# Plain fp32 products in place of split ones: 41 of 64 expert steps, and the values, keys and outputs of a linear layer

### What is the reference?

```python
x = x + nin(softmax(q k^T / sqrt(C)) v, Wp, bp)     # q, k, v of group_norm(x), one head of 128
t = tokens(x)
t = t + linear_attention(layer_norm(t))             # keys: softmax over tokens; 4 heads of 32
n = layer_norm(t); combine = top-2 of softmax(n @ router.T), normed to sum 1
for e in range(8):                                  # every expert on every token, all fp32
    h = gelu(n @ w1[e] + b1[e])
    t = t + combine[:, e:e+1] * (h @ w2[e] + b2[e])
```

### What does the change do?

The weighed tiles of 41 steps (`WHOLE`) are not split: one plain fp32 matmul takes them with the unsplit `w2_s`. The ring of weighed tiles grows from 4 to 6. The value products take the unsplit `h_f` and `wpv`, the keys and outputs the unsplit `uT`, `wqkv_s` and `m3`. The places of the last linear and routing work between the steps are changed.

```diff
-TAIL_AT = dict(m3=0, PV=1, o=2, st=3, OT=4, OTst=4, w0=10, w1=11, lg=12, u0=13, u1=16, lT=15, rA=16, kT=18, exp=19, rB=19, ks=19, z=16, p=19, rC=19, g=21, c=22)
-END_AT = dict(ctx=25, m2=27, m3=28, o=30, st=30, w0=35, w1=35, lg=37, lT=37, rA=37, exp=38, rB=37, rC=39, z=40, c=40)
-LAG, HELD = 5, 8
-POOL_AT = dict(n2=4, n1=9, nr=12, ab=18, n2e=30, nre=38)
+TAIL_AT = dict(m3=0, PV=1, o=2, st=5, OT=6, OTst=6, w0=12, w1=13, lg=14, u0=15, u1=19, lT=18, rA=19, kT=20, exp=21, rB=21, ks=21, z=19, p=22, rC=23, g=24, c=25)
+END_AT = dict(ctx=25, m2=27, m3=28, o=29, st=29, w0=34, w1=35, lg=36, lT=36, rA=36, exp=37, rB=36, rC=38, z=39, c=39)
+LAG, HELD, RING = 5, 8, 6
+POOL_AT = dict(n2=4, n1=9, nr=8, ab=18, n2e=30, nre=38)
+WHOLE = frozenset((2, 3, 4, 5, 6, 7, 8, 9, 10, 11, 12, 13, 14, 15, 16, 17, 18, 19, 20, 21, 22, 23, 24, 25, 26,
+                   27, 28, 29, 30, 31, 32, 33, 34, 37, 38, 39, 40, 42, 43, 44, 45))
+def splits_through(step):
+    return sum(t not in WHOLE for t in range(step + 1))
...
-        hs_ring = [m[:, n * BANK:(n + 1) * BANK] for m in (hs, h_f) for n in range(2)]
+        hs_ring = [m[:, n * BANK:(n + 1) * BANK] for m in (hs, h_f, hw) for n in range(2)]
...
+            def turn_u(place, n):                       # ScalarE
+                wait_filled(act, place, f"u{n}")
+                act.activation(half(uT, n), ps(place, f"u{n}"), ACT.Copy).then_inc(drained[place.bank(f"u{n}")], 1)
...
             def high(m, s):                             # ScalarE
+                if step in WHOLE:
+                    return
...
-                dve.wait_ge(e_hi, m * (2 * E) + s - 3)  # VectorE, weigh
-                wait_low(dve, m * (2 * E) + s - 4)
+                if before in WHOLE:                     # before = step - RING
+                    dve.wait_ge(e_y, before + 1)
...
             def lower(m, s):                            # VectorE
+                if step in WHOLE:
                     return
...
-                        last = product3(tile(dst, j), (tile(h_hi, i), tile(h_lo, i)), (wpv_hi[:, :], wpv_lo[:, :]))
+                        last = pe.matmul(tile(dst, j), tile(h_f, i), wpv[:, :], start=True, stop=True)
...
-                    whole(place, f"kT{n}", (l1k_hi[:, :], l1k_lo[:, :]), (half(uT_hi, n), half(uT_lo, n)))
+                    fill(place, f"kT{n}", pe.matmul(dst, wqkv_s[:, C:2 * C], half(uT, n), start=True, stop=True))
...
-                        last = product3(tile(dst, j), (tile(uT_hi, i), tile(uT_lo, i)), (m3_hi[:, :], m3_lo[:, :]))
+                        last = pe.matmul(tile(dst, j), tile(uT, i), m3[:, :], start=True, stop=True)
...
+                if step in WHOLE:                       # TensorE, outward
+                    pe.wait_ge(e_mul, step + 1)
+                    last = pe.matmul(dst, tile(w2_s, e), hs_ring[step % RING], start=False, stop=e == E - 1)
```

More of the change, by code:

```diff
@@ L75 @@
              + ROUTING["z"] + ROUTING["c"])
-TAIL_AT = dict(m3=0, PV=1, o=2, st=3, OT=4, OTst=4, w0=10, w1=11, lg=12, u0=13, u1=16, lT=15, rA=16, kT=18, exp=19, rB=19, ks=19, z=16, p=19, rC=19, g=21, c=22)
-END_AT = dict(ctx=25, m2=27, m3=28, o=30, st=30, w0=35, w1=35, lg=37, lT=37, rA=37, exp=38, rB=37, rC=39, z=40, c=40)
-LAG, HELD = 5, 8
-POOL_LOWS = ()
-POOL_AT = dict(n2=4, n1=9, nr=12, ab=18, n2e=30, nre=38)
-def lows_before(step, pooled):
-    return sum((s in POOL_LOWS) == pooled for s in range(step + 1))
+TAIL_AT = dict(m3=0, PV=1, o=2, st=5, OT=6, OTst=6, w0=12, w1=13, lg=14, u0=15, u1=19, lT=18, rA=19, kT=20, exp=21, rB=21, ks=21, z=19, p=22, rC=23, g=24, c=25)
[6 more added lines that the diff above has]
+    return sum(t not in WHOLE for t in range(step + 1))
 LINEAR_CHAIN, ROUTING_CHAIN = 5, 17
@@ L171, in conv_attention_moe @@
         l1qT = sb("l1qT", [C, C])
-        wq_hi, wq_lo, wk_hi, wk_lo, wpv_hi, wpv_lo, l1k_hi, l1k_lo, rt_hi, rt_lo = (
-            sb(n, [C, C], FP32R) for n in ("wq_hi", "wq_lo", "wk_hi", "wk_lo", "wpv_hi", "wpv_lo",
-                                           "l1k_hi", "l1k_lo", "rt_hi", "rt_lo"))
+        wpv = sb("wpv", [C, C])
+        wq_hi, wq_lo, wk_hi, wk_lo, rt_hi, rt_lo = (
+            sb(n, [C, C], FP32R) for n in ("wq_hi", "wq_lo", "wk_hi", "wk_lo",
+                                           "rt_hi", "rt_lo"))
         bout_row = sb("bout_row", [P, C])
@@ L182, in conv_attention_moe @@
                                       ("w1_hi", "w1_lo", "w2_hi", "w2_lo"))
+        w2_s = sb("w2_s", [C, E * C])
         h_f = sb("h_f", [C, T])
@@ L199, in conv_attention_moe @@
         u = sb("u", [P, TILES, C])
-        uT_hi, uT_lo = sb("uT_hi", [C, T], FP32R), sb("uT_lo", [C, T], FP32R)
+        uT = sb("uT", [C, T])
         p1 = sb("p1", [C, T])
@@ L204, in conv_attention_moe @@
         gT_s, ctx_s, m2T_s = (sb(n, [C, C]) for n in ("gT_s", "ctx_s", "m2T_s"))
-        m3_hi, m3_lo = sb("m3_hi", [C, C], FP32R), sb("m3_lo", [C, C], FP32R)
+        m3 = sb("m3", [C, C])
         wT_hi, wT_lo = sb("wT_hi", [C, B * T], FP32R), sb("wT_lo", [C, B * T], FP32R)
@@ L221, in conv_attention_moe @@
         comb = sb("comb", [P, 2, P])
-        gel, hs, out_s, z_in = (sb(n, [C, T]) for n in ("gel", "hs", "out_s", "z_in"))
+        gel, hs, hw, out_s, z_in = (sb(n, [C, T]) for n in ("gel", "hs", "hw", "out_s", "z_in"))
         cb_in = sb("cb_in", [P, HALVES, BANK], FP32R)
@@ L227, in conv_attention_moe @@
         wv_s, wp_s, wvT = gT_s, ctx_s, m2T_s
-        w1_raw, w2_raw = t1[:, :, :].rearrange("p a b -> p (a b)"), u[:, :, :].rearrange("p a b -> p (a b)")
+        w1_raw, w2_raw = t1[:, :, :].rearrange("p a b -> p (a b)"), w2_s[:, :]
         lgT = p1[0:E, :]
@@ L276, in conv_attention_moe @@
         qk_hi_made, v_hi_made, p_hi_made = sem("qk_hi_made"), sem("v_hi_made"), sem("p_hi_made")
-        u_hi_made, m3_hi_made, w_hi_made = sem("u_hi_made"), sem("m3_hi_made"), sem("w_hi_made")
+        w_hi_made = sem("w_hi_made")
         r_made = sem("r_made")
@@ L288, in conv_attention_moe @@
         share_first = [sem(f"share_first{e}") for e in range(1, QUAD)]
-        e_h, e_gelu, e_mul, e_hi, e_lo, e_lo_pool, e_y = (
-            sem(n) for n in ("e_h", "e_gelu", "e_mul", "e_hi", "e_lo", "e_lo_pool", "e_y"))
+        e_h, e_gelu, e_mul, e_hi, e_lo, e_y = (
+            sem(n) for n in ("e_h", "e_gelu", "e_mul", "e_hi", "e_lo", "e_y"))
         stored = [sem(f"stored{h}") for h in range(HALVES)]
@@ L308, in wait_low @@
         def wait_low(eng, step):
-            pooled = step in POOL_LOWS
-            eng.wait_ge(e_lo_pool if pooled else e_lo, lows_before(step, pooled))
+            eng.wait_ge(e_lo, splits_through(step))
         def first_batch(m):
@@ L624, in _ @@
                 batch(loop_place(b), b, b - 1, b - 2)
[L625 to L630, removed]
             norms = gathered(
@@ L640, in _ @@
             for step in range(B * 2 * E):
-                if step in POOL_LOWS:
-                    lower(step)
                 between_steps(norms, 0, step)
@@ L708, in turn_keys @@
                                    ).then_inc(drained[place.bank(unit)], 1)
-            def take_m3(place):
-                wait_filled(act, place, "m3")
-                act.activation(m3_hi[:, :], tile(ps(place, "m3"), 0), ACT.Copy).then_inc(m3_hi_made, 1)
             def take_logits(place):
@@ L735, in w_halves @@
                 return [wT_hi[:, bass.ds(lb * T + n * BANK, BANK)] for n in range(HALVES)]
-            uT_halves = [half(uT_hi, n) for n in range(HALVES)]
             def batch(place, b, la, lc):
@@ L748, in batch @@
                 project(place, "k1", k_hi, bk_c)
-                if lc is not None:
-                    take_m3(place)
                 project(place, "q1", q_hi, bqs_c)
@@ L782, in batch @@
                     for n in range(HALVES):
-                        turn_normed(place, "u", n, uT_halves, u_hi_made)
+                        turn_u(place, n)
                     softmax(b, 4)
@@ L814, in high @@
             def high(m, s):
-                act.wait_ge(e_mul, m * (2 * E) + s + 1)
-                if m * (2 * E) + s >= HELD:
+                step = m * (2 * E) + s
+                if step in WHOLE:
+                    return
+                act.wait_ge(e_mul, step + 1)
+                if step >= HELD:
                     act.wait_ge(e_y, m * (2 * E) + s + 1 - HELD)
-                act.activation(hs_hi[s % HELD], hs_ring[s % 4], ACT.Copy).then_inc(e_hi, 1)
+                act.activation(hs_hi[s % HELD], hs_ring[step % RING], ACT.Copy).then_inc(e_hi, 1)
             def experts(m, between):
@@ L833, in _ @@
             linear_and_routing = gathered(
-                (TAIL_AT["m3"], lambda: take_m3(TAIL)),
                 (TAIL_AT["PV"] + 3, lambda: take_o(TAIL, 1)),
                 *((TAIL_AT["w" + str(n)], lambda n=n: turn_normed(TAIL, "w", n, w_halves(lc), w_hi_made)) for n in range(2)),
-                *((TAIL_AT["u" + str(n)], lambda n=n: turn_normed(TAIL, "u", n, uT_halves, u_hi_made)) for n in range(2)),
```

(56 more changed lines are left out.)

### What did one profiled run look like?

The page is one execution under the profiler, slowest core; times in us unless marked ns, Lnnn a source line. Parts: engine busy times, 40 slices in busy tenths (PEclk is TensorE's granted clock), DMA queues, the critical chain, the costliest instruction groups (busy, mean ns, idle before and its releaser), DMA issues.

```text
span 356.8 us, 5541 instructions
## 1 busy us (share of the span) xinstructions
PE 313.8 (88%) x1686; PEld 259.8 (73%) x1686; DVE 274.2 (77%) x626; ACT 209.2 (59%) x368; POOL 108.3 (30%) x154
## 2 busy tenths in 40 slices
PE   3889979988989989699989989989969986969996
PEld 2778767966868878488778878767758864748884
DVE  4977466578586698876688977898988994679995
ACT  1437455556560675454358566578586762768883
POOL 3806700049102665400634200399400037000000
PEclk9998998999999999989999999999989996989999
DMA  6701000010000011000000127374501950229321
GB/s 177 245 1 61 0 3 0 0 62 0 0 2 1 2 59 61 2 11 0 0 0 0 59 82 239 161 310 153 211 0 53 365 199 0 68 79 400 133 64 59
DMA packets 12759, 29.61 MB, mean 83 GB/s; under 512 B 2192, under 2 KB 5952, under 8 KB 10816
## 3 DMA queue, kind: packets, MB, share of 16 engines
q1 hardware_dynamic: 11872, 29.00, 22.8%
q10 hardware_dynamic: 864, 0.33, 0.3%
HBM read 24.73 MB, written 4.59 MB: 82 GB/s over the span
## 4 chain that ended last, share of the span: by engine, by line
PE 51%; DVE 26%; ACT 9%; issue 7%; POOL 5%; DMA 1%; DVEq 1%; ACTq 0%; POOLq 0%
PE ring L1364 9%; PE ring L1366 8%; PE ring L1365 8%; PE scores L1364 5%; PE scores L1365 5%; PE scores L1366 5%; PE ring L1379 5%; DVE row_max L986 4%; DVE pT_lo L992 4%; POOL w_n L553 4%; ACT prob L673 3%; DVE lst L1022 2%; PE scores L1394 2%; ACT pT_hi L679 1%; DVE t L1011 1%
## 5 line engine op out<-in xcount | busy, mean ns | idle before, releaser
L811 ACT ACTIVATE gel<-scores,b_c 128x512 f32<-128x512 f32 x64 | 43.9, 686 | 25.6 <-PE scores L1366 25.2
L992 DVE TENSOR_TENSOR pT_lo<-ring,pT_hi 128x512 fp32r<-128x512 f32 x64 | 41.1, 682 | 20.1 <-ACT pT_hi L679 19.7
L673 ACT ACTIVATE prob<-scores,row_max 128x1024 f32<-128x1024 f32 x32 | 35.7, 1115 | 27.3 <-DVE row_max L986 27.3
L545 POOL TENSOR_SCALAR rstd<-lmv 128x8 f32<-128x8 f32 x8 | 1.8, 228 | 157.7 <-DVE lmv L1028 157.7
L986 DVE TENSOR_REDUCE row_max<-scores 128x1 f32<-128x1024 f32 x32 | 38.8, 1212 | 12.1 <-PE scores L1366 12.1
L1379 PE MATMUL ring<-ident,prob 128*128 128x128 f32 x256 | 36.2, 282 | 8.0 <-DVE pT_lo L992 2.2
L679 ACT ACTIVATE pT_hi<-ring 128x512 fp32r<-128x512 f32 x64 | 34.9, 596 | 8.2 <-PE ring L1379 8.2
L1379 PEld LDWEIGHTS ring<-ident,prob 128*128 128x128 f32 x256 | 29.2, 143 | 14.2 <-ACT prob L673 4.8
L1364 PE MATMUL scores<-k_both,q_hi 128*128 128x512 f32 x64 | 28.1, 439 | 1.0 <-DVE k_both L976 1.0
L1364 PE MATMUL scores<-wT_hi,w_hi 128*128 128x512 f32 x64 | 27.7, 433 | 0.0
L1366 PE MATMUL scores<-k_both,q_lo 128*128 128x512 f32 x64 | 26.0, 407 | 0.0
(11 more groups left out here) (280 smaller groups left out, 852.0 us busy)
## 6 DMA issues: line engine op xcount, KB each, us to landing
pT_hi<-scratch_s SPq DMA_DIRECT2D x8, 1024.0 KB, 5.6
prob<-scratch_s SPq DMA_DIRECT2D x4, 1024.0 KB, 7.1
k_both<-scratch_s SPq DMA_DIRECT2D x3, 1024.0 KB, 6.5
z_in<-scratch_z SPq DMA_DIRECT2D x8, 256.0 KB, 2.9
out_dram<-out_s SPq DMA_DIRECT2D x8, 256.0 KB, 2.1
xb<-in_x_dram SPq DMA_DIRECT2D x3, 512.0 KB, 3.3
scratch_z<-out_s SPq DMA_DIRECT2D x2, 512.0 KB, 3.2
k_both<-scratch_s SPq DMA_DIRECT2D x4, 256.0 KB, 5.1
```

What stands on the lines that cost most here:

```text
L673: act.activation(prob[:, i % 2, :], scores[:, 2 * (i % 2):2 * (i % 2) + 2, :].rearrange("p a t -> p (a t)"), ACT.Exp, bias=row_max[:, i:i ...
L811: act.activation(half(gel, s % 2), scores[:, s % 2, :], ACT.Gelu, bias=b1_c[:, s % E:s % E + 1]).then_inc(e_gelu, 1)
L992: dve.tensor_tensor(tile_group(pT_lo, n, i), as_tiles(ps(place, unit)), tile_group(pT_hi, n, i).bitcast(FP32), ALU.subtract).then_inc(drai ...
```

### What were the times without the change?

| | before |
|---|---|
| median of 3 runs | 357.57 us (357.35 to 357.59) |
| the profiled execution's own time | 358.52 us |
| its span in the trace | 356.8 us |
| TensorE matmul busy (PE) | 313.8 us (88%) |
| VectorE busy (DVE) | 274.2 us (77%) |
| ScalarE busy (ACT) | 209.2 us (59%) |
| GpSimd busy (POOL) | 108.3 us (30%) |
| chain that ended last | PE 51%, DVE 26%, ACT 9%, issue 7%, POOL 5% |
| mean granted TensorE clock | 0.967 |

### What happened to the run time?

New time over old: 0.9726, so faster.

The kernel takes 347.17 us (346.85 to 348.61), before 357.46 us in the same comparison: ratio 0.9726, 95% interval 0.9694 to 0.9758. It is faster by about 10 us. The prediction was 349.6 us. The execution that was traced took 358.52 us before, 1.1 us above the median, and 347.13 us after, so the two traces lie 11.4 us apart and the medians 10.3 us.

What follows compares the result with a forecast made beforehand. TensorE was taken to set the expert steps' time; attention alternates between row maxima, exponentials, turned probabilities and TensorE. About 4 us net gained in the expert stage plus 4 us in attention made 8 us, so 349.6 us; range 343 to 357 us.

Steps and rivals of the forecast that it cites:

- 4 us from attention: Attention batches: they lose about 4.5 us of TensorE work; most of that and some removed VectorE waits lie on the chain.
- 4 us from the expert stage: Expert stage: about 4 us net gained, from shorter TensorE waits less dearer plain products.
- 9.5 us of waits against 6 us of products: Expert stage: 9.5 us of TensorE waits go, while TensorE's work there grows by about 6 us.
- ScalarE's 25 us beside VectorE's 28 us: 41 whole expert steps: ScalarE's rounding copies (0.62 us each) and VectorE's subtractions (0.68 us each) are removed.
- 9 to 10 us of these 12.6 us: Expert stage: this much of TensorE's waits for second norm, weights' tile and key exponentials was expected to go.
- Its way to a slower kernel: Waits stay, attention hides its saving behind row maxima, 6 us paid in full: near 362 us; slower by over 0.2%, 0.11.
- a plain product of 512 columns at 0.88 us: TensorE's whole expert steps: estimated as four times 0.22 us, against 0.69 us for a split product.
- 7.8 were forecast: TensorE in the 41 whole expert steps: about 0.19 us more each, 7.8 us in all.
- the later places in the schedule: Between expert steps: they give queued VectorE, ScalarE and GpSimd work more time, helping 9 to 10 us of waits go.

### Why was the prediction right, and where it missed?

The change made the kernel faster by 10 us (347.17 against 357.46 us). The prediction said faster, 349.6 us, with 347.17 us inside its range. Its sum had 4 us from attention, where the traces show 4.1 us, and 4 us from the expert stage (its own terms, 9.5 us of waits against 6 us of products, give 3.5), where the traces show 7.3 us.

**The gain has two parts of like size: the plain products of the linear layer, and the whole steps, which pay through VectorE's relief.** The plain values, keys and outputs alone took the kernel from 357.38 to 351.99 us, 5.4 us. With the 41 whole steps and the ring of six added, at the old places, it took 348.71 us, 3.3 us less again; with the new places too it is 347.17 us, 4.8 us less than with the linear part alone. How these 4.8 us divide between steps and places is not resolved, as the intervals overlap.

What the whole steps relieve was shown by putting work back into the changed kernel. A split step costs VectorE a subtraction of 0.68 us besides its weighing product, and 41 steps no longer have it. With a subtraction put back on VectorE in those steps, its result used by nobody and ScalarE not waited for, the kernel took 357.22 us. With ScalarE's copy alone put back it took 349.29 us, not told apart from the change's 347.17. With both put back it took 358.31 us. TensorE had the same 512 matmul records in that stage in all four. So the prediction's step that listed ScalarE's 25 us beside VectorE's 28 us was half wrong: ScalarE had room for its copies, VectorE did not. These kernels keep the new places, which suit steps without subtractions, so their 10 us are the price of the subtractions in that schedule and not the share of the relief in the gain. At the old places the subtractions were not put back alone.

**The path from VectorE to TensorE.** While VectorE is nearly full (15.2 of 16 us in the kernel before, 228 to 244 us), the second norm that TensorE waits for is late, and so are the weighed tiles, without which neither the outward product nor the next gelu but one can start. Before the change TensorE waited 5.7 us for GpSimd's normed tiles (`w_n`), 3.5 us for the routing tile and 3.4 us for the key exponentials; after the change 1.4, 2.4 and 0.5 us, 8.3 us less. The prediction had 9 to 10 us of these 12.6 us going. All idle time of TensorE in the stage fell by 9.0 us, from 18.4 to 9.4; with VectorE's subtractions put back it was 16.3 us, with ScalarE's copies put back 11.0 us.

**GpSimd itself got faster, which the prediction did not see.** Its way to a slower kernel, in which the waits stay, rested on GpSimd's norms being untouched by the change. Their instructions are, but not their duration. The groups of GpSimd's normed tiles after 212 us (count, busy us, mean ns), for the kernel before:

```profile
L553 POOL TENSOR_SCALAR w_n<-t,rstd 128x128 f32<-128x128 f32 x16 | 14.0, 886 | 0.4 <-POOL rstd L549 0.4
```

for the kernel after:

```profile
L557 POOL TENSOR_SCALAR w_n<-t,rstd 128x128 f32<-128x128 f32 x16 | 9.9, 631 | 0.4 <-POOL rstd L553 0.4
```

with ScalarE's copies put back:

```profile
L557 POOL TENSOR_SCALAR w_n<-t,rstd 128x128 f32<-128x128 f32 x16 | 8.9, 568 | 0.4 <-POOL rstd L553 0.4
```

and with VectorE's subtractions put back:

```profile
L557 POOL TENSOR_SCALAR w_n<-t,rstd 128x128 f32<-128x128 f32 x16 | 13.6, 858 | 0.4 <-POOL rstd L553 0.4
```

The same 16 instructions take 858 or 886 ns in the mean with the subtractions in every step and 568 or 631 ns without. The Trainium skill, SBUF — State Buffer, Who interferes with whom, says that a VectorE instruction with two inputs in SBUF contends with a GpSimd instruction that reads SBUF; the subtraction is such a one, and this trace agrees, 886 against 631 ns. The weighing product, which stays, has two such inputs too. How much of the stage's gain is VectorE's own time and how much this slowing of GpSimd was not separated: putting the subtractions back brings both.

**TensorE's price was as said.** The prediction put a plain product of 512 columns at 0.88 us; the chain shows 0.86 us, 0.17 us over the three split matmuls, 7.0 us in 41 steps where 7.8 were forecast. The Trainium skill, FP8 and Floating Point Precision, TensorE Precision Notes, counts four passes through the array for true fp32; the trace agrees, a quarter of 0.86 us being 0.215 us, near the 0.23 us of one fp32r matmul (fp32r is the type of the split parts). At 128 columns the quarter of 0.22 us is 0.055 us, half of the 0.11 us of one fp32r matmul there; so a plain product is dearer than three split matmuls at 512 columns (0.86 against 0.69 us) and cheaper at 128 (0.22 against 0.34 us). With copies and subtractions in all steps, the plain products themselves changed 357.12 us into 358.31 us only, and the two intervals overlap. So by the medians most of the 7.0 us fell into time in which TensorE was idle anyway; in the two traces it was about half (TensorE's busy time in the stage rose by 7.7 us, its idle time fell by 3.8 us), but the traced execution of the all-split kernel, 354.31 us, was the shortest of its ten.

**The linear part paid where it was expected.** With values and outputs at 0.22 us instead of 0.34 us each, the attention part is 4.1 us shorter in the two traces (4 us predicted). That the agreement is so close is partly luck: in the seven traced kernels with these products the first gelu came at 211.1 to 212.7 us, 4.1 to 5.7 us earlier than in the one trace of the kernel before. The splits of these products' inputs went at the same time; what each of the two brings was not separated.

**The granted clock was left out of the sum, and the two traces show more of it than the medians do.** The sum for the expert stage was waits against products: 9.0 us of idle time less 5.5 us of work would give 3.5 us. TensorE's work there rose by about 5.5 us (7.0 for the outward products, 0.3 for two keys, less 1.8 for 16 outputs), but its busy time by only 1.7 us, while its mean granted clock rose from 0.95 to 0.99. The kernel before, in windows of 2 us:

```profile
292.00:294.00 2.00, 1.19 (x6) 0.65 (x4) 2.00 (x4) 2.00 (x4) 1.96 (x1) 1.00 0.21 86
294.00:296.00 2.00, 0.00 (x0) 0.00 (x0) 1.47 (x3) 0.33 (x1) 1.83 (x2) 1.00 0.00 0
296.00:298.00 2.00, 0.94 (x4) 0.72 (x4) 0.00 (x0) 0.00 (x0) 2.00 (x6) 0.58 0.00 0
298.00:300.00 2.00, 1.40 (x6) 1.23 (x6) 0.69 (x1) 0.68 (x2) 1.92 (x3) 0.50 0.00 0
300.00:302.00 2.00, 2.00 (x6) 1.52 (x6) 0.77 (x2) 1.31 (x3) 1.17 (x1) 0.50 0.00 0
```

TensorE stood idle for 3.9 us while GpSimd made the normed tiles; the clock fell to 0.50, its lower level of 1.2 GHz, and stayed there while TensorE was busy again, in full from 300 us. In this trace the wait thus cost more than its own length. After the change TensorE waited 1.4 us for these tiles, and the clock stayed at its upper level:

```profile
284.00:286.00 2.00, 0.57 (x6) 0.44 (x5) 0.72 (x1) 0.00 (x1) 2.00 (x5) 1.00 0.83 328
```

With copies and subtractions both put back, the same products took 127.26 us of busy time at a mean clock of 0.96, against 123.27 us at 0.99 after the change. But the 3.8 us (5.5 less 1.7) are a difference of two traces, and the traced execution of the kernel before had a mean clock of 0.967 over its span. Of 19 other executions of that kernel, 13 had 0.981, like the 0.980 of the kernel after, and took 357.14 us in the median; four had 0.966 or 0.967 and took 358.07 to 358.43 us. So the lower mean clock went with about 1.2 us there, and 10 us of gain remain at the same mean clock. Of the medians' 10.3 us the expert stage has some 4.6 to 6.2 us, an estimate (10.3 less the 4.1 to 5.7 us of attention): more than the 3.5 us of the sum. Where that rest comes from stays open.

**The new places were credited too early.** The prediction had the later places in the schedule give the work that TensorE waits for more time, and so end the waits. With the old places the changed kernel took 348.71 us, 1.5 us more and not resolved, and TensorE's waits for the normed tiles, the routing tile and the key exponentials were 6.7 us, 2.4 us more than with the new ones. With all steps split, the new places and the larger ring made the kernel slower: 357.12 us, against 351.99 us with the old places and the ring of four. Which of the two, places or ring, does that was not tried.

### What carries over to other kernels?

A slower instruction on the engine with the most work can pay if it takes work off the engine that this one waits for: look for the stretch where a helper is nearly full (in the kernel before VectorE, 15.2 of 16 us) and TensorE is not (14.5 us), and price the change there. Before a gain is put down to the clock, compare executions of both kernels at the same mean clock. When two engines lose work at once, ask which of them was full, for only that one pays. Places in a schedule are right for one balance of loads and may be wrong for another, so work put back into the new schedule can cost more than its removal from the old one gained.

### What did the hardware show unasked?

In these traces VectorE and GpSimd slow each other in both directions. The timeline of GpSimd in the kernel before (start us, us):

```profile
230.95 9.43 POOL L553 TENSOR_SCALAR w_n<-t,rstd 128x128 f32<-128x128 f32 x8 [0.22 <-POOL rstd L549]
...
248.64 2.82 POOL L563 TENSOR_TENSOR t<-t,w_n 128x1024 f32<-128x1024 f32 x1
```

and of VectorE in the same kernel:

```profile
249.13 2.88 DVE L1262 TENSOR_TENSOR h_f<-gel,pT_hi 128x512 f32<-128x512 f32 x1
```

The weighing product that started 0.5 us into GpSimd's residual addition took 2.88 us, where its median is 0.69 us, and ended 0.55 us after the addition. Eight normed tiles took 9.43 us beside a nearly full VectorE at 231 us, and 4.54 us at 294 us, where VectorE had little to do.
